# Quarter-image loops for ScalarE and VectorE, and a register-computed address, in the inverse stage of a spectral convolution

**Trace summary.** How to read it: one execution, slowest core, us unless ns; L and a number is a source line. 1 busy time by engine, 2 the same in 40 slices (tenths; PEclk the granted TensorE clock), 3 DMA queues, 4 the chain that set the end, 5 groups by cost and what they waited for, 6 DMA issues and landing times.

```text
span 2446.7 us, 112768 instructions
## 1 busy us (share of the span) xinstructions
PE 2077.4 (85%) x47589; PEld 1531.1 (63%) x47589; DVE 1474.3 (60%) x2311; ACT 1438.4 (59%) x2501; POOL 566.8 (23%) x525
## 2 busy tenths in 40 slices
PE   5676767676766679999999999999999999999978
PEld 1232423232455368878778778787787787888866
DVE  0000000000177868888888878787888887888844
ACT  2232333232488657767767667676676776777733
POOL 0000000000100733333333333333333333333300
PEclk8888889898988589999999999999999999999999
DMA  9999999999843159999989899898898988999978
GB/s 395 419 420 421 421 420 421 420 421 421 274 98 65 70 191 344 361 336 360 333 327 361 328 341 347 324 364 324 326 362 327 361 327 323 365 361 363 361 275 335
DMA packets 163741, 820.47 MB, mean 335 GB/s; under 512 B 64786, under 2 KB 65292, under 8 KB 65292
## 3 DMA queue, kind: packets, MB, share of 16 engines
q1 hardware_dynamic: 163164, 818.76, 89.0%
q0 software_dynamic: 432, 0.21, 0.1%
HBM read 550.69 MB, written 268.44 MB: 335 GB/s over the span
## 4 chain that ended last, share of the span: by engine, by line
PE 70%; DMA 15%; issue 6%; ACT 5%; DVE 3%; SPq 1%; ACTq 0%; DVEq 0%; POOL 0%; POOLq 0%
PE bank L524 21%; PE bank L562 21%; DMA ring<-in_x 15%; PE bank L552 9%; PE bank L533 9%; PE bank L387 5%; PE bank L420 2%; PE bank L403 2%; DVE brest L889 1%; ACT ring L230 1%; DVE ring L894 1%; ACT xt L721 1%; SPq L250 1%; PE bank L372 1%; ACT ring L644 1%
## 5 line engine op out<-in xcount | busy, mean ns | idle before, releaser
L343 POOL COPY copies<-spec 124x504 bf16 (+1 forms) x512 | 554.9, 1113 | 1109.6 <-PE bank L533 956.8
L721 ACT COPY xt<-bank 128x512 f32<-128x512 f32 x1024 | 552.9, 589 | 395.2 <-PE bank L524 346.0
L904 DVE TENSOR_TENSOR ring<-bank,ring 128x512 f32<-128x512 f32 x1024 | 636.1, 684 | 77.7 <-PE bank L562 77.6
L524 PE MATMUL bank<-ident,ring 128*128 128x128 f32 x4096 | 578.5, 285 | 57.9 <-ACT xt L721 37.1
L562 PEld LDWEIGHTS bank<-w_two,xt 64*64 64x64 f32 x32768 | 507.8, 136 | 107.6 <-issue 107.6
L524 PEld LDWEIGHTS bank<-ident,ring 128*128 128x128 f32 x4096 | 446.2, 143 | 171.5 <-ACT xt L721 109.8
L562 PE MATMUL bank<-w_two,xt 64*64 64x64 f32 x32768 | 544.1, 221 | 9.2 <-issue 9.0
L889 DVE SCALAR_TENSOR_TENSOR brest<-b,part,bank 126x512 f32<-126x512 bf16 x512 | 362.4, 745 | 235.9 <-ACT b L726 231.4
L387 PE MATMUL bank<-ring,dft_h 128*32 128x512 f32 x2048 | 302.8, 727 | 193.9 <-DMA ring<-in_x 160.1
L199 DVE COPY spec<-bank 128x336 f32<-128x336 f32 x64 | 47.7, 745 | 605.3 <-PE bank L403 599.9
L731 ACT CAST b<-brest 126x512 bf16<-126x512 f32 x512 | 317.9, 621 | 86.1 <-DVE brest L889 77.0
(11 more groups left out here) (46 smaller groups left out, 641.9 us busy)
## 6 DMA issues: line engine op xcount, KB each, us to landing
ring<-in_x SPq DMA_DIRECT2D x512, 1024.0 KB, 8.6
out_y<-ring SPq DMA_DIRECT2D x256, 1024.0 KB, 4.8
ring<-in_k_re SPq DMA_DIRECT2D x20, 320.0 KB, 3.6
ring<-in_k_im SPq DMA_DIRECT2D x20, 320.0 KB, 4.7
dft_w<-in_t_w SPq DMA_DIRECT2D x1, 160.0 KB
inv_w<-in_t_iw POOLq DMA_DIRECT2D x1, 124.0 KB, 9.0
ident<-in_t_id SPq DMA_DIRECT2D x1, 64.0 KB
inv_h<-in_t_ih POOLq DMA_DIRECT2D x1, 63.0 KB, 11.3
```

Source lines behind the costliest of these rows:

```text
L343: pool.tensor_copy(dst, src).then_inc(copies_in, 1)
L524: last = pe.transpose(bank[half][:, P * q:P * (q + 1)], ring[:, at:at + P], ident[:])
L721: act.copy(xt[:, d % 2, half * UNIT:(half + 1) * UNIT], bank[half][:]).then_inc(xt_in, 1)
L904: dve.tensor_tensor(x_unit, sub(bank[2 + u % 4][:], 0, [[1, UW], [UW, C]]), x_unit, ALU.add).then_inc(added, 1)
```

**Old kernel.**

| | before |
|---|---|
| median of 3 runs | 2451.24 us |
| the profiled execution, its own time | 2448.48 us |
| its span | 2446.7 us |
| TensorE matmuls busy | 2077.4 us (85%) |
| VectorE busy | 1474.3 us (60%) |
| ScalarE busy | 1438.4 us (59%) |
| GpSimd busy | 566.8 us (23%) |
| mean DMA rate over the span | 335 GB/s |

**Task.**

```python
# x: (16, 256, 256, 64) f32; kernel: (20, 20, 64, 64) complex; w_lin: (64, 64)
fft = jnp.fft.rfftn(x, axes=(1, 2))
idx1 = jnp.concatenate([jnp.arange(H - 10, H), jnp.arange(0, 10)])
modes = fft[:, idx1, :20, :]
modes = jnp.einsum('xyij,bxyj->bxyi', kernel, modes)
spec = zeros((B, H, W // 2 + 1, C)).at[:, idx1, :20, :].set(modes)
return jnp.fft.irfftn(spec, s=(H, W), axes=(1, 2)) + x @ w_lin.T + x
```

**Modification.** ScalarE and VectorE loop over quarters of an image in the inverse stage, as TensorE does. The last images are no longer written out: one quarter with three pairs of groups and a loop over the last four quarters follow. In VectorE's `row_part` the place of the result, until now a constant of the unrolled code, is computed from the loop's index. GpSimd's and SyncE's loops stay as they are.

```diff
+QUARTERS = TILES // 4
 # ScalarE
-            def inverse(b):
-                for t in range(TILES):
+            def quarter(Q, with_groups=4):
+                for t in range(4):
                     for i in range(4):
-                        take_x(b, 2 * t + i // 2, i % 2)
-                    for part_of in (first_part, second_part):
-                        for m in range(2):
-                            group(part_of, b, 2 * t + m + AHEAD)
+                        take_x(Q, 2 * t + i // 2, i % 2)
+                    if t < with_groups:
+                        for part_of in (first_part, second_part):
+                            for m in range(2):
+                                part_of(8 * Q + 2 * t + m + AHEAD, m)
...
-            inverse(0)
-            with act.Fori(1, NB - 3) as b:
-                inverse(b)
-            for b in range(NB - 3, NB):
-                inverse(b)
+            END = QUARTERS * NB
+            quarter(0)
+            with act.Fori(1, END - 5) as Q:
+                quarter(Q)
+            quarter(END - 5, with_groups=3)
+            with act.Fori(END - 4, END) as Q:
+                quarter(Q, with_groups=0)
 # VectorE
-            def row_part(par, n, v):
+            def row_part(n, v):
                 dve.wait_ge(b2_in, n + 1)
-                dve.scalar_tensor_tensor(sub(bst[par], v * W, [[C // GC * W, GC], [1, W]]),
+                at = W * C - n // GROUPS % 2 * (W * C) + n % GROUPS * W
+                dve.scalar_tensor_tensor(sub(bst_both, at, [[C // GC * W, GC], [1, W]]),
                                          b2[:, v % 2, :].rearrange("p (c w) -> p c w", c=GC), part[:, 1:2],
...
-            def add_x(b, u):
-                j = u // 4
-                at = j % SLOTS_3 * TILE + u // 2 % 2 * 2 * UNIT + u % 2 * C
+            def add_x(Q, s, r):
+                at = s // 2 * TILE + s % 2 * 2 * UNIT + r * C
...
-            def inverse(b, par):
-                for t in range(TILES):
-                    pair = [2 * t + m + AHEAD for m in range(2)]
-                    for m in pair:
-                        group(rest, b, m)
+            def quarter(Q, with_groups=4):
+                for t in range(4):
+                    if t < with_groups:
+                        for m in range(2):
+                            rest(8 * Q + 2 * t + m + AHEAD, m)
                     for u in range(4):
-                        add_x(b, 4 * t + u)
-                    for m in pair:
-                        group(lambda _, n, v: row_part((par + m // GROUPS) % 2, n, v), b, m)
+                        add_x(Q, 2 * t + u // 2, u % 2)
+                    if t < with_groups:
+                        for m in range(2):
+                            row_part(8 * Q + 2 * t + m + AHEAD, m)
...
-            inverse(0, 0)
-            with dve.Fori(0, (NB - 4) // 2) as i:
-                inverse(2 * i + 1, 1)
-                inverse(2 * i + 2, 0)
-            for b in range(NB - 3, NB):
-                inverse(b, b % 2)
+            END = QUARTERS * NB
+            quarter(0)
+            with dve.Fori(1, END - 5) as Q:
+                quarter(Q)
+            quarter(END - 5, with_groups=3)
+            with dve.Fori(END - 4, END) as Q:
+                quarter(Q, with_groups=0)
```

More of the change, by code:

```diff
@@ L587, in _ @@
                 whole_inverse_w(n, n)
-            END = 4 * NB
+            END = QUARTERS * NB
             quarter(0)
@@ L715, in _, with take_x, first_part @@
                 take_spread(10, i)
[L717 to L723, removed]
+            def take_x(Q, s, half):
+                act.wait_ge(xt_done, 2 * (8 * Q + s) + half + 1)
+                wait(act, unit_done, 8 * Q + s - 1)
+                act.copy(xt[:, s % 2, half * UNIT:(half + 1) * UNIT], bank[half][:]).then_inc(xt_in, 1)
+            def first_part(n, v):
                 act.wait_ge(iw_done, n + 1)
@@ L726, in first_part, with second_part @@
                 act.copy(b1[:, v % 2, :], bank[6 + v % 2][0:BROWS, :]).then_inc(b1_in, 1)
-            def second_part(b, n, v):
+            def second_part(n, v):
                 act.wait_ge(brest_in, n + 1)
@@ L731, in second_part @@
                 act.copy(b2[:, v % 2, :], brest[:, v % 2, :]).then_inc(b2_in, 1)
-            def inverse(b):
-                for t in range(TILES):
+            def quarter(Q, with_groups=4):
+                for t in range(4):
                     for i in range(4):
-                        take_x(b, 2 * t + i // 2, i % 2)
-                    for part_of in (first_part, second_part):
-                        for m in range(2):
-                            group(part_of, b, 2 * t + m + AHEAD)
[L741 to L745, removed]
-            inverse(0)
-            with act.Fori(1, NB - 3) as b:
-                inverse(b)
-            for b in range(NB - 3, NB):
-                inverse(b)
+                        take_x(Q, 2 * t + i // 2, i % 2)
[3 more added lines that the diff above has]
+                                part_of(8 * Q + 2 * t + m + AHEAD, m)
+            first_part(0, 0)
+            for n in range(AHEAD):
+                if n + 1 < AHEAD:
+                    first_part(n + 1, n + 1)
+                second_part(n, n)
+            END = QUARTERS * NB
[5 more added lines that the diff above has]
+                quarter(Q, with_groups=0)
         @block.vector
@@ L883, in _, with rest @@
                 take_spread(10, i)
-            def rest(b, n, v):
+            def rest(n, v):
                 dve.wait_ge(b1_in, n + 1)
@@ L897, in row_part @@
                                          ALU.mult, ALU.add).then_inc(b_in, 1)
-            def add_x(b, u):
-                j = u // 4
-                at = j % SLOTS_3 * TILE + u // 2 % 2 * 2 * UNIT + u % 2 * C
+            def add_x(Q, s, r):
+                at = s // 2 * TILE + s % 2 * 2 * UNIT + r * C
                 x_unit = sub(ring[:], at, [[2 * C, UW], [1, C]])
-                dve.wait_ge(unit_done, b * STEPS + u // 2 + 1)
-                dve.tensor_tensor(x_unit, sub(bank[2 + u % 4][:], 0, [[1, UW], [UW, C]]), x_unit,
+                dve.wait_ge(unit_done, 8 * Q + s + 1)
+                dve.tensor_tensor(x_unit, sub(bank[2 + 2 * (s % 2) + r][:], 0, [[1, UW], [UW, C]]), x_unit,
@@ L905, in add_x @@
                                   ALU.add).then_inc(added, 1)
-            def inverse(b, par):
-                for t in range(TILES):
-                    pair = [2 * t + m + AHEAD for m in range(2)]
-                    for m in pair:
-                        group(rest, b, m)
-                    for u in range(4):
-                        add_x(b, 4 * t + u)
-                    for m in pair:
-                        group(lambda _, n, v: row_part((par + m // GROUPS) % 2, n, v), b, m)
-            rest(0, 0, 0)
@@ L918, in _ @@
[L918 to L921, removed]
-            inverse(0, 0)
-            with dve.Fori(0, (NB - 4) // 2) as i:
-                inverse(2 * i + 1, 1)
-                inverse(2 * i + 2, 0)
-            for b in range(NB - 3, NB):
-                inverse(b, b % 2)
+            def quarter(Q, with_groups=4):
[3 more added lines that the diff above has]
+                            rest(8 * Q + 2 * t + m + AHEAD, m)
+                    for u in range(4):
+                        add_x(Q, 2 * t + u // 2, u % 2)
+                    if t < with_groups:
+                        for m in range(2):
+                            row_part(8 * Q + 2 * t + m + AHEAD, m)
@@ L930, in tables @@
+            rest(0, 0)
+            for n in range(AHEAD):
+                if n + 1 < AHEAD:
+                    rest(n + 1, n + 1)
+                row_part(n, n)
+            END = QUARTERS * NB
+            quarter(0)
[4 more added lines that the diff above has]
+                quarter(Q, with_groups=0)
 def tables():
```

**Effect.** Run time went down by 2.7%.

The changed kernel took 2386.56 us, the median of four runs (2382.74 to 2392.46), against 2452.99 us before (four runs, 2450.58 to 2455.81): a ratio of 0.9731, 95% interval 0.9707 to 0.9755. That is 66.4 us less. The profiled execution took 2382.74 us, its span 2380.9 us.

A forecast was written before the change was run, and what follows sets the result against it. The prediction took TensorE to set the pace, except at ScalarE's loop ends, where it starves. Removing 11 pauses of 6.1 us gave 2451 - 67 = 2384 us; it named 2386 us, range 2370 to 2415.

The forecast's parts named there:

- one large term: ScalarE's image-long loop in the inverse stage: 11 pauses of 6.1 us, 67 us, all on the path, would go.
- The price of a pause: Two tiles at ScalarE's loop end took 17.83 us instead of 11.48; less 0.20 us, a stall costs about 6.1 us.
- The ScalarE waits that the prediction counted: ScalarE's waits for nothing that the profile shows, before the change: 11 of them, 49.1 us in total.
- Why a quarter should be short enough: TensorE's quarter-long loop, with far more instructions, loses only 0.20 us at its end; ScalarE's short body should need no refetch.
- VectorE's loop end: VectorE's two-image loop ended inside ScalarE's pause and its body becomes short too, so nothing should surface there.
- The registers in row_part: Some ten added operations on VectorE in each row_part, expected to be covered by 0.6 us of idle time a tile.
- The feared 118 us: Strongest way to end slower: VectorE's register work overruns its slack by 0.5 us a tile over 236 tiles, about 2500 us.
- GpSimd's image-long loop: GpSimd keeps this loop; a pause there, hidden until now, could give back some microseconds of the gain.
- a pause at every quarter's end: Weaker way to end slower: 48 more pauses of 6.1 us at the quarters' ends, about 2740 us.

**Why the prediction was right, and what its steps rested on.**

The prediction was 2386 us (2370 to 2415), the measured time 2386.56 us, 66.4 us less than the 2452.99 of before. That they agree within 1 us is luck: runs of the changed kernel lay between 2382.7 and 2392.5 us, the sum itself gave 2384, with no term for the 2 us more, and its one large term came out 4 us too big.

**The main cause** is that ScalarE's image-long loop body was too long to stay at hand. At each of its 11 branches back in the inverse stage ScalarE stood for about 4.8 us until its instructions were brought in again, and TensorE, which sets the pace there, starved: the 11 pauses cost about 63 of the 66 us, and with the quarter loop none is left. Shown by runs: with the quarter loop on ScalarE alone the kernel took 2390.8 us; with it on VectorE alone 2451.4, as before. With ScalarE's body at half an image it took 2388.5 us, at three quarters 2389.5, with its loop written out 2383.9, all without a pause; at four quarters, begun elsewhere than before, 2456.8, with 12 pauses. Instruction packets in 1000 us of the inverse stage were 73 before, 1 after, 1 with three quarters, 51 with four, 22 written out. Of the 73, some 49 were ScalarE's and 26 VectorE's, as the kernels with only one of the two loops long had. So what costs time is a branch back to code that is no longer held: long code read straight on, fetched as it goes, had no pause.

The Trainium skill, page "Runtime: NRT & Kernel Launch", section "Instruction fetch mechanics", says that instructions are brought in straight ahead while the engine works, and that a taken branch to a place outside what is held has to wait for a fetch. The trace agrees on both: no pause with 22 packets in straight code, 4.8 us at each branch back over an image's code.

**The price of a pause** was put at 6.1 us: two tiles that took 17.83 us instead of 11.48, less 0.2 us for TensorE's own loop end, which costs 0.28 us in the changed kernel. At that place it held: an image there went from 98.95 to 93.0 us, which is 5.9 us. The 6.1 us are 3.3 us in which TensorE stood and 2.85 us in which its matmuls ran slow behind it, at a granted clock of 0.59 over 7.13 us. But one pause stood for all 11. Behind the first two the granted clock was 0.79 and 0.76, and they cost 4.7 and 4.8 us. The term as summed was 11 x 6.1 = 67 us; the 11 images measured about 63 us more than as many of the changed kernel. The ScalarE waits that the prediction counted, 49.1 us, are 4.5 us each where the chain shows 4.8, as ScalarE's last operation before the branch ran on for some 0.5 us behind it. Reading only the 4.8 us of the pause would have given 53 us, only the 3.3 us of standing 36.

**Why a quarter should be short enough** was argued from TensorE, which loops over a longer body without such a pause. The conclusion held, the argument was weak: what TensorE holds says little of ScalarE. The border for ScalarE was found only by the runs, between three and four quarters of an image. By the same page and section of the Trainium skill, TensorE holds 128 KiB of instructions and most other engines 32 KiB; no run here measured either size, but that TensorE's body stayed while ScalarE's did not agrees with it.

**VectorE's loop end** was said to lie inside ScalarE's pause and to come to nothing, and with the short body nothing surfaced. With VectorE's two-image loop kept beside ScalarE's quarters it did surface, five times. From the branch to the next instruction VectorE paused 4.35 us, nearly as long as ScalarE, but four operations issued before the branch ran on for 2.7 us of it. So 1.63 us lay on the chain at 1533.04 us, and TensorE lost 0.3 us, where I had expected 6 in that experiment. The 2390.8 us of that kernel and the 2386.6 us of the whole change cannot be told apart.

**The registers in row_part**, put at some ten operations each, were expected to fit into VectorE's 0.6 us of idle time a tile. They did. With only VectorE's part changed the time stood at a ratio of 1.0000 to before, and VectorE's wait for ScalarE in the changed kernel is 118.3 us over 172 tiles, 0.69 us each. The feared 118 us didn't come. The count was too high: the trace of the changed kernel has 114870 instructions, that with VectorE's old loop 113173, which is some three more for each of the 512 row_parts, whatever else the quarter loop adds included.

**GpSimd's image-long loop** was thought able to show a pause of its own once ScalarE's no longer hid it. It didn't: GpSimd's longest wait in the changed kernel, from 1200 to 2200 us, is 4.0 us and is for TensorE, and with one instruction packet in these 1000 us its loop is not fetched again. Nor did a pause at every quarter's end appear.

Left open: where the border lies for VectorE, whose loop ran only at two images and at a quarter, and why the clock fell for a shorter time behind the first two pauses than behind the later ones.

**What to carry to other kernels.**

A wait for nothing that the profile shows, of one length, once for each branch back of a loop, was here a branch to instructions that had to be brought in again. To tell, compare the instruction packets of the stretch; then make the body shorter or write it out, and see both go. Find the border by bodies of two, three and four parts, on the engine concerned. Price such a pause by the time between two undisturbed pieces of the engine that sets the pace, since the slow matmuls behind it can cost nearly as much as the standing; and price more than one, since they need not cost the same. Work that an engine has already been given when it branches hides its part of the pause.

**What the runs showed of the hardware.**

- The border is sharp: from three to four quarters of an image in ScalarE's body, pauses go from none to 4.8 us each, and the time from 2389.5 to 2456.8 us. A half, three quarters and no loop at all lie within 6 us of one another.
- ScalarE's pause hardly varies: 4.7 to 4.9 us at every branch back, whether the loop begins after four or two quarters. VectorE's, from branch to next instruction, was 4.35 us, of which operations issued before covered 2.7 us.
- After 3.3 us of standing, TensorE ran the next pieces at about half speed (eight turnings in 1.97 us instead of 0.95). Over the 7.13 us behind a pause the granted clock was 0.59 at the sixth and 0.79 and 0.76 at the first two, and the pauses cost 5.9, 4.7 and 4.8 us.
